# One convolution tap of the first two value units on ScalarE and GpSimd, and a new order of steps and banks

## What was changed

The value tap of the token before (t-1) of units 0 and 1 goes another way: ScalarE writes it to a buffer (`vr`) in a second pass over the bank, GpSimd adds that buffer into `vT` shifted by a token, and VectorE adds two taps in place of three. Units 2 and 3 and all of q and k keep three taps on VectorE. The code for both ways stands in the kernel before; a constant chooses:

```diff
-ALL_TAPS_V = (0, 1, 2, 3)
+ALL_TAPS_V = (2, 3)
```

The lists of all engines are laid out anew. Their beginnings:

```diff
 tensor:
-        open>0 ab>1 proj.0.0>0 gate.0.0>2 proj.0.1>1 proj.0.2>3 proj.0.3>4 proj.1.0>5*2 vproj.0.0>0*2
-        proj.1.1>6 proj.1.2>7*3 gate.0.1>1*1 proj.1.3>3*1 vproj.0.1>2 decay.0.0>1 decay.0.1>4*1 decay.0.2>5
+        open>0 ab>1*2 proj.0.0>0 vproj.0.0>2 proj.0.1>1 proj.0.2>3 proj.0.3>4 proj.1.0>5*1 proj.1.1>6*1
+        gate.0.0>0 vproj.0.1>1*1 proj.1.2>7*3 proj.1.3>3 vproj.0.2>0*1 norms.0>4 decay.0.0>5 proj.2.0>2
 ...
 gpsimd:
-        x_root decay.0.0 decay.0.1 decay.0.2 decay.0.3 decay.1.0 set_units.0 decay.1.1 weigh.0.0 k_root.0
-        weigh.0.1 decay.1.2 weigh.0.2 weigh.0.3 decay.1.3 gam weigh.1.0 weigh.1.1 weigh.1.2 weigh.1.3 decay.2.0
+        x_root set_units.0 decay.0.0 decay.0.1 decay.0.2 vconv_add.0.0 decay.0.3 decay.1.0 vconv_add.0.1
+        weigh.0.0 decay.1.1 weigh.0.1 weigh.0.2 decay.1.2 vconv_add.0.2 decay.1.3 weigh.0.3 weigh.1.0 weigh.1.1
+        weigh.1.2 weigh.1.3 vconv_add.0.3 decay.2.0 decay.2.1 decay.2.2 k_root.0 decay.2.3 gam decay.3.0
```

More of the change, by code:

```diff
@@ L73 @@
     "sync": """
-        sub_out.0 sub_out.1 sub_in.0 sub_in.1 sub_done.0 blocks.0 blocks.1 sub_out.2 sub_out.3 sub_in.2
-        sub_in.3 sub_done.1 blocks.2 blocks.3 experts_in store.0 store.1""",
+        sub_out.0 sub_out.1 sub_in.0 sub_in.1 sub_done.0 blocks.0 sub_out.2 sub_out.3 sub_in.2 sub_in.3
+        blocks.1 sub_done.1 blocks.2 blocks.3 experts_in store.0 store.1""",
     "tensor": """
-        open>0 ab>1 proj.0.0>0 gate.0.0>2 proj.0.1>1 proj.0.2>3 proj.0.3>4 proj.1.0>5*2 vproj.0.0>0*2
@@ L78 @@
-        proj.1.1>6 proj.1.2>7*3 gate.0.1>1*1 proj.1.3>3*1 vproj.0.1>2 decay.0.0>1 decay.0.1>4*1 decay.0.2>5
[L79 to L101, removed]
-    "scalar": """
[L103 to L118, removed]
@@ new lines @@
+        open>0 ab>1*2 proj.0.0>0 vproj.0.0>2 proj.0.1>1 proj.0.2>3 proj.0.3>4 proj.1.0>5*1 proj.1.1>6*1
+        gate.0.0>0 vproj.0.1>1*1 proj.1.2>7*3 proj.1.3>3 vproj.0.2>0*1 norms.0>4 decay.0.0>5 proj.2.0>2
+        decay.0.1>5 decay.0.2>4 decay.0.3>6 normsT.0>1 vproj.0.3>4 decay.1.0>6 proj.2.1>1 kk.0.0>57 decay.1.1>3
+        norms.1>2 proj.2.2>0 decay.1.2>5 normsT.1>2 decay.1.3>7 proj.2.3>6 kk.0.1>23 kk.1.0>74 kk.1.1>51
+        qk.0.0>23 proj.3.0>4*1 decay.2.0>1*2 proj.3.1>5*1 proj.3.2>0 vt.0.0>2*5 gate.0.1>3*2 vt.0.1>1
@@ new lines @@
+        gate.0.2>2 vt.0.2>6 gate.0.3>7*3 gam>1 decay.2.1>3*2 qk.0.1>13 decay.2.2>4*1 decay.2.3>2*3
+        decay.3.0>6*1 norms.2>5 vt.0.3>1*2 ktok.0>4*4 vproj.1.0>2 qk.1.0>53 vproj.1.1>7*2 gate.1.0>6*3
+        normsT.2>6*2 vproj.1.2>3*1 proj.3.3>5 decay.3.1>1 gate.1.1>6 decay.3.2>1*1 kk.2.0>20*1 ktok.1>1*1
+        vproj.1.3>5*1 norms.3>6 kk.2.1>02 qk.1.1>47 normsT.3>6*2 kk.3.0>13*1 qk.2.0>02 Y32.0>6 decay.3.3>4*1
+        TY.0>1 WY.0>3 kk.3.1>46 gate.1.2>0 Y64.0.0>5 vt.1.0>4 vt.1.1>6 Y64.0.1>1 W64.0.0>5 vt.1.2>3 vt.1.3>2
@@ new lines @@
+        vproj.2.0>5 y.0.0>47 vproj.2.1>1 Y32.1>4 state.0>7 vproj.2.2>0 o.0.0>64*1 WY.1>5 TY.1>4 ks.0>76
+        Y64.1.0>4 W64.0.1>3 Y64.1.1>1 gate.1.3>2 y.0.1>36 ktok.2>4 qs.0>52 W64.1.0>3 o.0.1>67 vproj.2.3>1
+        y.1.0>36 qk.2.1>47 state.1>3 turn.0.0>62 o.1.0>50 attn.0.0>3 turn.0.1>47 ks.1>26 W64.1.1>1 gate.2.0>4
+        vt.2.0>1 vt.2.1>2 gate.2.1>6 y.1.1>17 vt.2.2>0 qk.3.0>52 qs.1>01 vt.2.3>6 vproj.3.0>4 vproj.3.1>2
+        o.1.1>57 vproj.3.2>6 attn.0.1>5 ktok.3>7 vproj.3.3>0 qk.3.1>31 Y32.2>7 gate.2.2>4 gate.2.3>1*1 WY.2>4
@@ new lines @@
+        Y32.3>1 TY.2>7 turn.1.0>53 Y64.2.0>7 Y64.2.1>4 W64.2.0>2 turn.1.1>71 y.2.0>23 WY.3>4 TY.3>6 state.2>0
+        o.2.0>23 qs.2>60 ks.2>23 Y64.3.0>1 W64.2.1>4 Y64.3.1>7 W64.3.0>2 y.2.1>43 attn.1.0>7 vt.3.0>1 vt.3.1>5
+        vt.3.2>7 gate.3.0>3 o.2.1>51 vt.3.3>2 y.3.0>34 W64.3.1>7 state.3>3 o.3.0>06 turn.2.0>34 ks.3>15
+        gate.3.1>7 attn.1.1>0 gate.3.2>2 turn.2.1>03 attn.2.0>7 gate.3.3>0 turn.3.0>32 attn.2.1>7 attn.3.0>2
+        qs.3>71 y.3.1>25 hT.0>3 o.3.1>46 up.0.0.0>3*1 up.0.0.1>4 up.0.0.2>6 up.0.1.0>1 up.0.1.1>3 up.0.1.2>7
@@ new lines @@
+        logits.0>4 up.0.2.0>0 down.0.0>6 turn.3.1>25 up.0.2.1>1 attn.3.1>7 up.0.2.2>2 up.0.3.0>7 up.0.3.1>5
+        up.0.3.2>0 hT.1>3 up.0.4.0>4 logits.1>3 down.0.1>61 down.0.2>23 up.0.4.1>5 up.0.4.2>0 up.1.0.0>7
+        up.1.0.1>4 up.1.0.2>5 up.1.1.0>0 up.1.1.1>7 up.1.1.2>5 down.0.3>04 down.0.4>75 up.1.2.0>1 up.1.2.1>6
+        down.1.0>2 up.1.2.2>0 up.1.3.0>5 up.1.3.1>6 down.1.1>01 up.1.3.2>7 up.1.4.0>5 up.1.4.1>6 down.1.2>27
+        up.1.4.2>0 down.1.3>51 down.1.4>06""",
+    "scalar": """
+        open ab proj.0.0 proj.0.1 proj.0.2 proj.0.3 vproj.0.0 silu_k.0 proj.1.0 proj.1.1 gate.0.0 silu_q.0
+        proj.1.2 vproj.0.1 decay.0.0 proj.1.3 norms.0 vproj.0.2 decay.0.1 proj.2.0 decay.0.2 decay.0.3 silu_k.1
+        silu_q.1 proj.2.1 vproj.0.3 norms.1 decay.1.0 proj.2.2 decay.1.1 decay.1.2 decay.1.3 vsilu.0.0 silu_k.2
+        proj.2.3 vsilu.0.1 proj.3.0 proj.3.1 decay.2.0 proj.3.2 vt.0.0 gate.0.1 vt.0.1 gam decay.2.1 silu_q.2
+        gate.0.2 vt.0.2 silu_k.3 decay.2.2 norms.2 decay.2.3 gate.0.3 decay.3.0 gate.1.0 vproj.1.0 vproj.1.1
+        vt.0.3 proj.3.3 decay.3.1 decay.3.2 silu_q.3 gate.1.1 vproj.1.2 vproj.1.3 norms.3 Y32.0 decay.3.3
+        vsilu.1.0 TY.0 vsilu.1.1 WY.0 Y64.0.0 W64.0.0 vt.1.0 vproj.2.0 Y64.0.1 y.0.0 vproj.2.1 gate.1.2 Y32.1
+        vt.1.1 o.0.0 state.0 vproj.2.2 vt.1.2 TY.1 squares.0.0 vt.1.3 W64.0.1 vsilu.2.0 gate.1.3 Y64.1.0 WY.1
+        y.0.1 W64.1.0 Y64.1.1 o.0.1 vproj.2.3 y.1.0 squares.0.1 turn.0.0 state.1 vsilu.2.1 turn.0.1 W64.1.1
+        vt.2.0 vt.2.1 o.1.0 y.1.1 vt.2.2 gate.2.0 gate.2.1 squares.1.0 vt.2.3 vproj.3.0 vproj.3.1 o.1.1
+        squares.1.1 vproj.3.2 Y32.2 gate.2.2 gate.2.3 Y32.3 TY.2 WY.2 Y64.2.0 turn.1.0 W64.2.0 vproj.3.3
+        Y64.2.1 vsilu.3.0 y.2.0 state.2 TY.3 o.2.0 turn.1.1 WY.3 Y64.3.0 W64.2.1 Y64.3.1 vsilu.3.1 squares.2.0
+        y.2.1 vt.3.0 vt.3.1 gate.3.0 W64.3.0 o.2.1 vt.3.2 y.3.0 squares.2.1 state.3 o.3.0 W64.3.1 squares.3.0
+        vt.3.3 turn.2.0 gate.3.1 gate.3.2 turn.2.1 turn.3.0 y.3.1 hT.0 o.3.1 up.0.0.0 squares.3.1 up.0.0.1
+        gate.3.3 up.0.0.2 up.0.1.0 up.0.1.1 up.0.1.2 turn.3.1 up.0.2.0 up.0.2.1 up.0.2.2 up.0.3.0 up.0.3.1
+        up.0.3.2 hT.1 logits.0 logits.1 up.0.4.0 up.0.4.1 up.0.4.2 up.1.0.0 up.1.0.1 up.1.0.2 up.1.1.0 up.1.1.1
@@ L121 @@
         open xnorm ab log_decays.0 log_decays.1 conv.0.0.1 log_decays.2 conv.0.0.2 log_decays.3 conv.0.1.1
[L122 to L140, removed]
@@ L141 @@
-        vconv.1.3.3 kk.3.1 ktok.1 qk.2.0 solve.1.0.0 solve.1.0.1 solve.1.1.0 solve.1.1.1 solve.1.2.0
-        solve.1.2.1 solve.1.3.0 solve.1.3.1 solve.1.4.0 solve.1.4.1 solve.1.5.0 solve.1.5.1 vconv.2.0.1
-        solve.1.6.0 vconv.2.0.2 solve.1.6.1 solve.1.7.0 solve.1.7.1 w_o solve.1.8.0 vconv.2.0.3 solve.1.8.1
-        solve.1.9.0 ks.0 qk.2.1 gating.0.0 solve.1.9.1 solve.1.10.0 vconv.2.1.1 solve.1.10.1 solve.1.11.0
-        solve.1.11.1 qs.0 solve.1.12.0 vconv.2.2.1 solve.1.12.1 solve.1.13.0 solve.1.13.1 solve.1.14.0
@@ L146 @@
-        vconv.2.1.2 vconv.2.3.1 vconv.2.2.2 solve.1.14.1 solve.1.15.0 solve.1.15.1 vconv.2.1.3 gating.0.1
-        solve.1.16.0 solve.1.16.1 solve.1.17.0 vconv.2.3.2 vconv.2.2.3 solve.1.17.1 solve.1.18.0 solve.1.18.1
-        vconv.2.3.3 solve.1.19.0 solve.1.19.1 solve.1.20.0 solve.1.20.1 ks.1 solve.1.21.0 solve.1.21.1
-        solve.1.22.0 attn.0.0 solve.1.22.1 attn.0.1 solve.1.23.0 solve.1.23.1 solve.1.24.0 solve.1.24.1
-        solve.1.25.0 solve.1.25.1 solve.1.26.0 solve.1.26.1 solve.1.27.0 solve.1.27.1 solve.1.28.0 solve.1.28.1
@@ L151 @@
-        solve.1.29.0 solve.1.29.1 solve.1.30.0 solve.1.30.1 sub_done.1 qk.3.0 ktok.2 qk.3.1 qs.1 ktok.3
-        gating.1.0 vconv.3.0.1 vconv.3.0.2 vconv.3.1.1 vconv.3.2.1 attn.1.0 vconv.3.0.3 vconv.3.1.2 vconv.3.2.2
-        vconv.3.1.3 vconv.3.3.1 vconv.3.3.2 gating.1.1 vconv.3.2.3 vconv.3.3.3 ks.2 qs.2 gating.2.0 gating.2.1
-        attn.1.1 attn.2.0 gating.3.0 ks.3 attn.2.1 attn.3.0 hnorm.0.0 hnorm.0.1 hnorm.0.2 qs.3 up.0.0.0
-        up.0.0.1 up.0.0.2 logits.0.0 gating.3.1 logits.0.1 up.0.1.0 attn.3.1 hnorm.1.0 hnorm.1.1 up.0.1.1
@@ L156 @@
-        up.0.1.2 hnorm.1.2 down.0.0 up.0.2.0 up.0.2.1 up.0.2.2 logits.1.0 route.0.0 logits.1.1 route.1.0
-        route.0.1 route.0.2 route.0.3 up.0.3.0 route.1.1 route.1.2 route.0.4 up.0.3.1 route.0.5 route.1.3
-        route.0.6 route.0.7 route.1.4 route.0.8 route.0.9 up.0.3.2 route.0.10 route.1.5 up.0.4.0 route.1.6
-        route.0.11 up.0.4.1 route.1.7 route.0.12 up.0.4.2 route.0.13 route.1.8 route.0.14 route.0.15 route.1.9
-        up.1.0.0 up.1.0.1 route.0.16 route.0.17 route.0.18 up.1.0.2 up.1.1.0 route.1.10 route.1.11 route.0.19
@@ L161 @@
-        route.1.12 route.1.13 up.1.1.1 route.1.14 route.1.15 route.1.16 down.0.1 route.1.17 route.1.18
-        route.1.19 down.0.2 up.1.1.2 down.0.3 down.0.4 up.1.2.0 up.1.2.1 up.1.2.2 down.1.0 up.1.3.0 up.1.3.1
-        down.1.1 up.1.3.2 down.1.2 up.1.4.0 up.1.4.1 up.1.4.2 down.1.3 down.1.4""",
-    "gpsimd": """
```

(48 more changed lines are left out.)

7 lines of the change are left out of this document (added).

## The program it belongs to

```python
# x: (16, 256, 128), 16 heads, key width 64, value width 128, all float32
x = x + attn(layernorm(x));  x = x + ffn(layernorm(x))

def attn(x):
    q, k, v = (silu(causal_conv4(x @ w, taps)) for w, taps in ((w_q, conv_q), (w_k, conv_k), (w_v, conv_v)))
    beta = sigmoid(x @ w_b) * 2;  g = -exp(A_log) * softplus(x @ w_a + dt_bias)
    q, k = l2norm(q), l2norm(k)
    o = gated_delta_rule(q, k, v, g, beta)        # a scan over the tokens, per head
    return (rms(o) * norm_w * silu(x @ w_g)) @ w_out
def ffn(x):
    # softmax router, top 2 of 8 experts (176 wide), and a shared expert (352 wide)
    return sum_e(weight_e * (silu(x @ wg_e) * (x @ wu_e)) @ wd_e) + (silu(x @ swg) * (x @ swu)) @ swd
```

## Where the time went without the edit

| what | value |
|---|---|
| median of 3 runs | 295.8 us (294.1 to 296.38) |
| profiled execution: its own time, span of its slowest core (6) | 295.19 us, 293.4 us |
| spans of cores 0 to 7 | 285.1, 291.9, 286.4, 290.0, 283.5, 290.5, 293.4, 284.8 us |
| busy on core 6: PE, DVE, ACT, POOL | 263.0, 210.2, 181.8, 86.0 us |
| chain that ended last: PE, DVE, POOL, issue, ACT, SP queue, DMA | 51, 22, 8, 6, 6, 4, 3% |

### Its profile

How to read it: one execution, slowest core, us unless ns; L and a number is a source line. 1 busy time by engine, 2 the same in 40 slices (tenths; PEclk the granted TensorE clock), 3 DMA queues, 4 the chain that set the end, 5 groups by cost and what they waited for, 6 DMA issues and landing times.

```text
span 293.4 us, 6563 instructions; the slowest of 8 cores (283.5 to 293.4 us)
## 1 busy us (share of the span) xinstructions
PE 263.0 (90%) x2443; PEld 194.7 (66%) x2443; DVE 210.2 (72%) x578; ACT 181.8 (62%) x384; POOL 86.0 (29%) x95
## 2 busy tenths in 40 slices
...
GB/s 107 80 241 222 1 2 1 13 104 28 0 1 2 0 146 103 98 72 2 3 3 0 2 31 168 138 203 2 2 2 1 122 4 3 0 0 2 0 21 18
DMA packets 39343, 14.32 MB, mean 49 GB/s; under 512 B 31792, under 2 KB 37264, under 8 KB 39312
## 3 DMA queue, kind: packets, MB, share of 16 engines
...
...
## 4 chain that ended last, share of the span: by engine, by line
PE 51%; DVE 22%; POOL 8%; issue 6%; ACT 6%; SPq 4%; DMA 3%; DVEq 0%; POOLq 0%
PE bank L486 46%; DVE qkT L1051 5%; DVE y L1102 3%; DVE y L1105 3%; DVE vT L1051 3%; DMA w_gate<-in_L_attn_w_g 3%; POOL gm L1344 2%; POOL eb L1365 2%; PE bank L585 2%; DVE vr L1162 2%; DVE eb L1126 2%; POOL m_tok L1308 2%; PE bank L692 2%; ACT eb L921 2%; SPq L408 1%
## 5 line engine op out<-in xcount | busy, mean ns | idle before, releaser
L486 PE MATMUL bank<-xT,w_qk 128*128 128x256 f32 (+2 forms) x92 | 38.0, 504 | 0.5 <-issue 0.5
L1051 DVE SCALAR_TENSOR_TENSOR vT<-bank,taps_v,vT 128x510 f32<-128x510 f32 (+2 forms) x48 | 34.1, 739 | 0.8 <-ACT vT L841 0.7
L486 PE MATMUL bank<-xT,w_val 128*128 128x256 f32 (+2 forms) x92 | 34.6, 459 | 0.0
L1344 POOL TENSOR_TENSOR gm<-con,g_tok 128x512 f32<-128x512 f32 x16 | 16.6, 1044 | 49.7 <-PE bank L486 25.3
L1373 POOL TENSOR_TENSOR vr<-vr,m_tok 128x512 f32<-128x512 f32 x16 | 16.9, 1066 | 31.9 <-ACT vr L854 31.8
L1051 DVE SCALAR_TENSOR_TENSOR qkT<-bank,taps_k,qkT 128x510 f32<-128x510 f32 (+2 forms) x24 | 17.8, 747 | 10.3 <-ACT qkT L813 10.0
L486 PEld LDWEIGHTS bank<-xT,w_qk 128*128 128x128 f32 (+1 forms) x92 | 16.9, 202 | 9.8 <-issue 6.1
L1162 DVE SCALAR_TENSOR_TENSOR vr<-vr,o_fac,sgate 128x128 f32<-128x128 f32 x64 | 19.4, 374 | 5.6 <-POOL o_fac L1319 5.2
L486 PE MATMUL bank<-w_gate,xT 128*128 128x512 f32 x32 | 17.4, 636 | 6.6 <-DMA w_gate<-in_L_attn_w_g 6.6
L945 ACT ACTIVATE nt<-bank 128x256 f32<-128x256 f32 (+1 forms) x30 | 10.8, 385 | 18.1 <-PE bank L486 13.4
L1365 POOL TENSOR_TENSOR eb<-eb,neg_b 128x512 f32<-128x512 f32 x16 | 16.3, 1045 | 16.0 <-DVE neg_b L1077 15.5
...
## 6 DMA issues: line engine op xcount, KB each, us to landing
sub_in<-nt SPq DMA_DIRECT2D x16, 64.0 KB, 2.2
...
nt<-sub_out SPq DMA_DIRECT2D x16, 64.0 KB, 3.0
...
tinv<-sub_out SPq DMA_DIRECT2D x12, 64.0 KB, 2.8
...
```

The costliest lines, as they stand in the source:

```text
L486: return T.matmul(o, l, r, start=start, stop=stop)
L1051: ins = V.scalar_tensor_tensor(out=dst[:, :, d:], in0=src[:, :, 0:SEQ - d], scalar=t[:, TAPS - 1 - d:TAPS - d], in1=dst[:, :, d:], op0=ALU ...
L1344: G.tensor_tensor(by_pair(gm[:, (n - 1) % 2]), le_mask.unsqueeze(1).unsqueeze(1).broadcast_to([P, SEQS, 2, P]), over_cols(at_unit(g_tok, u ...
```

## Timing with the edit

Faster: a run takes 1.0% less time than it did.

The kernel takes 292.5 us (median of 4 runs, 291.3 to 293.2) where before it took 295.5 us in the same comparison: a ratio of 0.990, 95% interval 0.986 to 0.993. The profiled execution took 291.29 us; the spans of its cores are 283.7 to 289.5 us, where they were 283.5 to 293.4 us.

The account below looks back on a forecast made before the run. VectorE was taken to bound the slowest core for the first 110 us, a full TensorE from 120 us. The sum 8 - 2.2 + 2.2 - 1 = 7 us, nearly all kept, took 295.8 us to 289 us, between 284 and 295.

Parts of the forecast that it names:

- The wait for the gate's weights: Head: value product replaces the gate product TensorE waited for; 8 of VectorE's 8.67 us won on the slowest core.
- Three passes fewer in the first solve: First solve: three of the 8 passes of 0.74 us that VectorE drops fall within it, 2.2 us won.
- Three passes more ahead of the decays' last input: VectorE, ahead of the decays' last input: three more passes stand there, making it 2.2 us later.
- GpSimd's stretch as long: GpSimd up to unit 1's last weighing: three adds, about 1.05 us each, replace a root; length stays the same.
- ScalarE 1 us: ScalarE gets 8 more passes where it is already busy 19.77 of 20 us; counted as 1 us lost.
- the 7 us of the sum: End of the first solve, slow core: 8 - 2.2 + 2.2 - 1 = 7 us won.
- The full TensorE behind it keeps nearly all: From 120 us on TensorE is full, so nearly all of the front's 7 us should be kept to the end.
- The strongest way to the other side: 20 to 100 us: ScalarE's tap and GpSimd's add in series make ScalarE the limit; about 297 us; slower: chance 0.09.

Follow-up runs that it names:

- the head alone: Kernel before with only the first gate product and first value product changed over on TensorE, taps and other lists kept: ratio to before 0.981 (0.971 to 0.991).

## Looking back

### Why the prediction was right in its direction and wrong in its size

**The main cause of the 3 us.** The gain comes from one exchange at the head: TensorE no longer stands for the gate's weights behind the first projection. With that exchange alone in the old kernel the time was 0.981 of before (0.971 to 0.991, from three executions); the full change has 0.990 (0.986 to 0.993). The moved tap and the new order add nothing to it in sum. With all taps left on VectorE in the new order, the same head included, the time was 1.004 of before: the new order costs about 2% against the head alone, and the moved tap returns 1.4%. A part of that cost lies behind the second solve, where TensorE now runs at half clock (1.2 GHz) for 10.2 us or more on every core. With ten products put between the small ones ahead of that stretch, it was gone and the time was 0.973 of before; with the same ten products placed behind it, it stayed and the time was 0.9905.

**The wait for the gate's weights, counted at 8 us on the slowest core and 2 or 3 on the cores that waited less.** Right in kind, too large on the slowest core: the third of VectorE's convolution passes starts 5.9 us earlier there (24.6 to 18.7 us), and 4.9 us in the median of the cores. TensorE waited 3.4 to 6.6 us for these weights on six cores and not at all on two.

**Three passes fewer in the first solve, minus 2.2 us.** The passes went, but the solve grew from 34.2 to 35.9 us. The forecast had no term for this: GpSimd's products now fall into the solve, and its 62 two-operand steps took 23.4 us in sum for 21.1 us: a step beside a GpSimd product took 1.21 us where its neighbour took 0.34 us. With six more such products in it the sum was 26.3 us and the solve 39.7 us long. The Trainium skill says it in "SBUF — State Buffer", section "Who interferes with whom": a VectorE instruction with two SBUF inputs contends with a GpSimd instruction that reads SBUF. The trace agrees with the 1.21 us. By the same section an instruction with at most one SBUF input does not contend, outside the modes that use both ports; the tap passes, which read one tensor from PSUM and one from SBUF, agree with 739 ns before and after.

**Three passes more ahead of the decays' last input, plus 2.2 us; GpSimd's stretch as long; ScalarE 1 us.** From the third tap pass to the decays' last input it takes 9.5 us for 7.7 us, 1.8 us more. From there to VectorE's last product with the second unit's weighed decays it takes 23.8 us for 27.1 us, so this stretch grew shorter by 3.3 us, a gain that the forecast had not seen and that hid the loss in the solve. An add took GpSimd 1.27 us and not 1.05 us, but the new list puts more behind the last weighing than the one root of 2.9 us that the forecast counted. ScalarE's 1 us was not measured by itself. On the slowest core the first solve ends 6.6 us earlier (103.8 to 97.2 us), close to the 7 us of the sum, but by luck: its terms missed on both sides. In the median of the cores it ends 2.7 us earlier.

**"The full TensorE behind it keeps nearly all", that is, what the front wins stays won to the end.** This is the step that failed. The slowest core was 8.5 us ahead when the third unit's first block products were copied (183.7 to 175.2 us) and 3.9 us ahead at the end (293.4 to 289.5 us). From that point to the end it takes 112.3 us for 108.1 us, in the median of the cores. I took "TensorE busy 20 of 20 us" for a fixed amount of work; but busy time at half clock does about half the work. Sixteen instructions of the attention output took 1.95 us at full clock (core 0 after the change) and 3.49 us where the clock stood at half for most of them (core 6 before it). The kernel before had lost time in the same way elsewhere: behind the first solve all its cores stood at half clock for 3.4 to 10.2 us, and the new order has no such stretch there. From the first unit's block products to the third's it takes 67.3 us for 70.4 us. So the new order won 3.1 us there and lost 4.2 us behind the second solve. Ahead of the stretch, the new order has the third and the fourth unit's 32x32 products in one run from about 176 to 180 us; the old one had 128x128 transposes and output products among them, and three cores of eight fell for 3.4 us. That ten larger products in this run kept the clock up is shown; which property of the run brings the fall is not. The products are small, and TensorE also stood idle for 0.82 of the 4 us ahead of the fall (core 3), which the ten products filled. The Trainium skill, "TensorE: Matmul & The Clock Gate", Part 1, says that the clock follows how busy TensorE has been recently; the two placements of the ten products agree.

**The strongest way to the other side: ScalarE's second pass and GpSimd's add lie in series ahead of the values' silu and hold ScalarE up.** It did not happen in the new order, but it is real: with the head and the tap in the old order, ScalarE stood 12.6 us for the adds and the time was 1.009 of before. In the new order the tap is worth 1.4%: with the taps back on VectorE it was 1.004.
